# Attention with a gated low-rank layer on eight cores: the last four heads by halves of the tokens, with output tiles beside the second half

### Which function is being tuned?

```python
xn = layernorm(x)
q, k, v = xn @ Wq.T, xn @ Wk.T, xn @ Wv.T          # heads of 128, each K/V head shared by 4 Q heads
q, k = rope(q), rope(k)
attn = softmax(where(causal, q @ k.T / sqrt(128), -1e9))
s = (attn @ v).reshape(B, S, 4096) @ Wo.T
logits = xn @ Wr.T                                 # 4 experts, the two largest kept
gates = softmax(top2(logits))
delta = sum_e gates_e * (xn @ A_e.T) @ B_e.T       # rank 16
out = x + s * silu(delta)
```

### What was edited?

The last group of heads (28 to 31) is projected and attended first for tokens 0 to 1023, then for tokens 1024 to 2047, so its four Q weight blocks are loaded twice. The packing of steps is gone: one step per slot up to step 704, then 8 steps in 9 slots. The last 58 slots with steps lie beside output tiles. These are reordered: blocks 0 to 6 for the first two `c`, then blocks 0 to 6 for the last two, then the rest; the first seven Wo blocks are therefore loaded twice as well. The last two heads are kept on chip (before: one), and 14 or so tiles instead of 8 have their gate made with Exp and Ln. There are 5 probability buffers `pr` instead of 6; the gates get two buffers of their own, and `sg` is one buffer.

```diff
+LG = NKV - 1
+LH = 4 * LG
+for _g in range(LG):
+    OBS += [("Q", _g, 0), ("Q", _g, 1), ("K", _g + 1, 0), ("Q", _g, 2), ("Q", _g, 3), ("V", _g + 1, 0)]
+NFULL = len(OBS)
+OBS += [("Q", LG, _n) for _half in (0, 1) for _n in range(4)]
+NOB = len(OBS)
-PU = [(o, c) for c in range(NC) for o in (0, 1)] + [(o, c) for o in range(2, NOB) for c in range(NC)]
+PU = [(o, c) for c in range(NC) for o in (0, 1)] + [(o, c) for o in range(2, NFULL) for c in range(NC)]
+PU += [(NFULL + 4 * _half + _n, 2 * _half + _c) for _half in (0, 1) for _n in range(4) for _c in (0, 1)]
-UNITS = [(h, j) for h in range(NQH) for j in range(4)]
+UNITS = [(h, j) for h in range(LH) for j in range(4)]
+UNITS += [(h, 2 * _half + _c) for _half in (0, 1) for h in range(LH, NQH) for _c in (0, 1)]
+KEPT_HEADS = 2
-NP = 6
+NP = 5
-FAST, SLOW, SLOW_SLOTS = 680, 744, 40
+FAST = 24 * LH + 32
 def slot_of(s):
-    if s < FAST:
-        return FIRST_SLOT + s
-    if s < SLOW:
-        return FIRST_SLOT + FAST + ((s - FAST) * SLOW_SLOTS + 63) // 64
-    return FIRST_SLOT + FAST + SLOW_SLOTS + s - SLOW
+    return FIRST_SLOT + s + max(0, s - FAST) // 8
-TILES = [(nb, c) for c in range(NC) for nb in (0, 1)] + [(nb, c) for nb in range(2, 32) for c in range(NC)]
+EARLY = 7
+TILES = [(nb, c) for nb in range(EARLY) for c in (0, 1)] + [(nb, c) for nb in range(EARLY) for c in (2, 3)]
+TILES += [(nb, c) for nb in range(EARLY, 32) for c in range(NC)]
+WO_NB = [*range(EARLY), *range(EARLY), *range(EARLY, 32)]
+BLOCKS = [("P", p) for p in range(NPU)] + [("T", k) for k in range(NT)]
...
     def pool_load_o(g, c):
-        n = 4 * (NQH - 2) + c + 1
+        n = STORE_OF[(NQH - KEPT_HEADS - 1, c)] + 1
         g.wait_ge(d_ost[0], 16 * ((n + 1) // 2))
         g.wait_ge(d_ost[1], 16 * (n // 2))
-        g.wait_ge(s_proj, NPU - NC + c + 1)
+        g.wait_ge(s_proj, PU_OF[(("Q", LG, 3), c)] + 1)
-        g.dma_start(xn[c][:, 0:31 * TC],
+        g.dma_start(xn[c][:, 0:(NQH - KEPT_HEADS) * TC],
...
-        for o in range(3, NOB):
+        for o in range(3, NOB - 2):
             pool_load_w(g, o)
-        pool_load_wo(g, 0)
-        for c in range(NC - 1):
-            pool_load_o(g, c)
-        pool_load_wo(g, 1)
-        pool_load_o(g, NC - 1)
-        for nb in range(2, 32):
-            pool_load_wo(g, nb)
+        pool_load_o(g, 0)
+        pool_load_w(g, NOB - 2)
+        pool_load_w(g, NOB - 1)
+        pool_load_o(g, 1)
+        for w in range(4):
+            pool_load_wo(g, w)
+        pool_load_o(g, 2)
+        pool_load_wo(g, 4)
+        pool_load_o(g, 3)
+        for w in range(5, len(WO_NB)):
+            pool_load_wo(g, w)
```

More of the change, by code:

```diff
@@ L22 @@
 NC = S // TC
-NOB = NQH + 2 * NKV
+NWB = NQH + 2 * NKV
 INV_H = 1.0 / H
@@ L41 @@
 PU_OF = {(OBS[o], c): p for p, (o, c) in enumerate(PU)}
-NSLOT = 4 * NPU
 START = 2 * NC
@@ L48, in ob_block @@
     return {"Q": 4 * g + n, "K": NQH + g, "V": NQH + NKV + g}[kind]
+UNITS = [(h, j) for h in range(LH) for j in range(4)]
+UNITS += [(h, 2 * _half + _c) for _half in (0, 1) for h in range(LH, NQH) for _c in (0, 1)]
+UNIT_OF = {x: u for u, x in enumerate(UNITS)}
+KEPT_HEADS = 2
+STORED = [x for x in UNITS if x[0] < NQH - KEPT_HEADS]
+STORE_OF = {x: n for n, x in enumerate(STORED)}
 CHUNKS = []
-for _h in range(NQH):
-    for _i in range(16):
+for _h, _j in UNITS:
+    for _i in range(4 * _j, 4 * _j + 4):
         if _i < 8:
@@ L95 @@
 OEV_AT = {LAST_CHUNK[x] + PV_LAG: u for u, x in enumerate(UNITS)}
[L96 to L99, removed]
-TILES = [(nb, c) for c in range(NC) for nb in (0, 1)] + [(nb, c) for nb in range(2, 32) for c in range(NC)]
-NT = len(TILES)
[L105 to L112, removed]
+EARLY = 7
+TILES = [(nb, c) for nb in range(EARLY) for c in (0, 1)] + [(nb, c) for nb in range(EARLY) for c in (2, 3)]
+TILES += [(nb, c) for nb in range(EARLY, 32) for c in range(NC)]
+NT = len(TILES)
+WO_NB = [*range(EARLY), *range(EARLY), *range(EARLY, 32)]
+TILE_W = [nb if k < 2 * EARLY else nb + EARLY for k, (nb, c) in enumerate(TILES)]
+LAST_TILE = {w: k for k, w in enumerate(TILE_W)}
+FIRST_OF_C = {}
+for _k, (_nb, _c) in enumerate(TILES):
+    FIRST_OF_C.setdefault(_c, _k)
+BLOCKS = [("P", p) for p in range(NPU)] + [("T", k) for k in range(NT)]
+PU_BLOCK = {n: b for b, (kind, n) in enumerate(BLOCKS) if kind == "P"}
+TILE_BLOCK = {n: b for b, (kind, n) in enumerate(BLOCKS) if kind == "T"}
+END_SLOT = 4 * len(BLOCKS)
+DELTA_AT = {4 * b - 3: k for k, b in TILE_BLOCK.items()}
+NTAIL = sum(x <= max(STEPS) for x in DELTA_AT)
+TAIL_GATE_AT = {4 * TILE_BLOCK[k] - 2: k for k in range(NTAIL)}
+OUT_AT = {4 * b + 4: k for k, b in TILE_BLOCK.items()}
+for _h, _j in UNITS:
+    _s = LAST_CHUNK[(_h, _j)]
+    assert slot_of(_s + 1 - 4 * (1 if _j < 2 else 2)) >= 4 * PU_BLOCK[PU_OF[(("Q", _h // 4, _h % 4), _j)]] + 7
+    assert _h < NQH - 1 or slot_of(_s + PV_LAG) < 4 * TILE_BLOCK[FIRST_OF_C[_j]] + 4
+    assert _h < NQH - KEPT_HEADS or slot_of(_s + PV_LAG) >= 4 * PU_BLOCK[PU_OF[(("Q", LG, 3), _j)]] + 4
 MAX_CNT, MIN_CNT, EA_CNT, CMB_CNT = [], [], [], []
@@ L145, in build_nc @@
     xT = nc.dram_tensor("xT", [H, S], F32, kind="ExternalInput")
-    Wblk = nc.dram_tensor("Wblk", [NOB, 128, 4096], F32, kind="ExternalInput")
+    Wblk = nc.dram_tensor("Wblk", [NWB, 128, 4096], F32, kind="ExternalInput")
     Wo_blk = nc.dram_tensor("Wo_blk", [32, 128, 4096], F32, kind="ExternalInput")
@@ L193, in build_nc @@
             ost = [sb(p1b, f"ost{i}", [128, TC], BF16) for i in range(2)]
+            gt3 = [sb(p1b, f"gt{i}", [128, TC], BF16) for i in range(2)]
+            sg = sb(p1b, "sg", [128, TC], F32)
         with ExitStack() as p0:
@@ L229, in build_nc @@
         outst = [sb(p3, f"outst{i}", [128, TC], F32) for i in range(2)]
[L230 to L233, removed]
+    wb = [wg[0], wg[1], wgx]
     def psums(*shapes):
@@ L253, in build_nc @@
     d_wk = sem("d_wk")
-    d_w = [sem(f"d_w{i}") for i in range(2)]
-    d_wo = [sem(f"d_wo{i}") for i in range(3)]
+    d_w = [sem(f"d_w{i}") for i in range(3)]
     d_ost = [sem(f"d_ost{i}") for i in range(2)]
@@ L296, in wait_weights, with wo_loads, wait_bank @@
             e.wait_ge(d_w[o % 2], 16 * ((o + 1) // 2))
+    def wo_loads(w):
+        return w // 3 + 1 + (NOB // 2 - 1, NOB // 2, 0)[w % 3]
+    def wait_bank(e, b):
+        kind, n = BLOCKS[b]
+        if kind == "T":
+            e.wait_ge(s_mul, n + 1)
+        elif n >= START and OBS[PU[n][0]][0] == "V":
+            e.wait_ge(s_vev, VT_CNT[n])
+        else:
+            wait_evicted(e, n)
     def pe_column_sums(t):
@@ L356, in pe_eighth @@
         if k == 0 and x == 0:
-            if c == 0:
+            if c == (2 if o >= NOB - 4 else 0):
                 wait_weights(t, o)
             if p >= 2:
[L360 to L363, removed]
+                wait_bank(t, PU_BLOCK[p] - 2)
             if p >= START and o == 2:
@@ L366, in pe_eighth @@
         for hb in range(8 * k + 4 * x, 8 * k + 4 * x + 4):
-            mm = t.matmul(p_pr[p % 2][:], weights(o)[:, hb * 128:(hb + 1) * 128], xn[c][:, hb * TC:(hb + 1) * TC],
+            mm = t.matmul(p_pr[PU_BLOCK[p] % 2][:], weights(o)[:, hb * 128:(hb + 1) * 128], xn[c][:, hb * TC:(hb + 1) * TC],
                           start=(hb == 0), stop=(hb == NHB - 1))
@@ L429, in pe_scores @@
         h, i, b, nb, end = CHUNKS[s]
-        g, qi = h // 4, 4 * h + i // 4
+        g, qi = h // 4, UNIT_OF[(h, i // 4)]
         if s == 0:
@@ L457, in pe_values @@
         if r == 0 and b == 0:
-            u = 4 * h + j
+            u = UNIT_OF[(h, j)]
             if u >= 1:
@@ L473, in pe_delta @@
             t.wait_ge(s_mid2, NC)
[L474 to L478, removed]
+        wait_bank(t, TILE_BLOCK[k] - 2)
+        t.matmul(p_pr[TILE_BLOCK[k] % 2][:], bcat[:, nb * 128:(nb + 1) * 128], mids[:, c * TC:(c + 1) * TC],
                  start=True, stop=True).then_inc(s_dl, 1)
@@ L484, in pe_output @@
             t.wait_ge(s_gate, k + 1)
-            t.wait_ge(d_wo[nb % 3], 16 * (nb // 3 + 1))
-            if nb == 0:
+            t.wait_ge(d_w[TILE_W[k] % 3], 16 * wo_loads(TILE_W[k]))
+            if k == FIRST_OF_C[c]:
                 t.wait_ge(d_o[c], 16)
         for h in range(8 * q + 4 * x, 8 * q + 4 * x + 4):
-            if nb == 0 and h == NQH - 1:
-                t.wait_ge(s_oev, 4 * NQH - NC + c + 1)
-            mm = t.matmul(p_pr[k % 2][:], wo[nb % 3][:, h * 128:(h + 1) * 128], xn[c][:, h * TC:(h + 1) * TC],
+            if k == FIRST_OF_C[c] and h >= NQH - KEPT_HEADS:
+                t.wait_ge(s_oev, UNIT_OF[(h, c)] + 1)
+            mm = t.matmul(p_pr[TILE_BLOCK[k] % 2][:], wb[TILE_W[k] % 3][:, h * 128:(h + 1) * 128], xn[c][:, h * TC:(h + 1) * TC],
                           start=(h == 0), stop=(h == NQH - 1))
@@ L496, in pe_dense @@
     def pe_dense(t, sl, x):
[L498 to L501, removed]
+        kind, n = BLOCKS[sl // 4]
+        if kind == "P":
+            pe_eighth(t, n, sl % 4, x)
+        else:
+            pe_output(t, n, sl % 4, x)
     def pe_program(t):
```

(72 more changed lines are left out.)

### What did one profiled run look like?

The page is one execution under the profiler, slowest core; times in us unless marked ns, Lnnn a source line. Parts: engine busy times, 40 slices in busy tenths (PEclk is TensorE's granted clock), DMA queues, the critical chain, the costliest instruction groups (busy, mean ns, idle before and its releaser), DMA issues.

```text
span 2919.7 us, 53560 instructions; the slowest of 8 cores (2887.3 to 2919.7 us)
## 1 busy us (share of the span) xinstructions
PE 2788.8 (96%) x16968; PEld 1442.1 (49%) x17296; DVE 1791.3 (61%) x4165; ACT 1024.9 (35%) x2266; POOL 71.0 (2%) x126
## 2 busy tenths in 40 slices
PE   6999999999999999999999998847999999999999
PEld 4645555555555555555555554423444444444444
DVE  2688888888888888878878888835112111211121
ACT  0034555555455555545545555524100000000000
POOL 3000000000000000000000000000000000000000
PEclk9999999999999999999999999978999999999999
DMA  9947676666666767666676666798444444444342
GB/s 159 153 75 119 118 119 121 117 117 116 118 119 117 121 109 118 115 115 120 116 121 116 118 117 116 157 177 173 116 116 103 121 105 113 116 108 117 101 116 72
DMA packets 654132, 348.68 MB, mean 119 GB/s; under 512 B 589920, under 2 KB 605920, under 8 KB 642912
## 3 DMA queue, kind: packets, MB, share of 16 engines
q1 hardware_dynamic: 636640, 226.10, 40.5%
q0 software_dynamic: 17216, 119.13, 22.5%
HBM read 255.55 MB, written 49.81 MB: 105 GB/s over the span
## 4 chain that ended last, share of the span: by engine, by line
PE 88%; DMA 5%; DVE 3%; issue 2%; ACT 1%; SPq 1%; POOL 0%; DVEq 0%; ACTq 0%; POOLq 0%
PE pp L367 41%; PE pp L491 29%; PE p_o L464 7%; PE ps L444 7%; DMA ptt<-pr 3%; DMA wg<-Wblk 1%; PE pp L478 1%; ACT pr L577 1%; DVE negm L865 1%; PE pg L329 1%; SPq L978 1%; PE prt L330 0%; DVE ps L863 0%; DVE pr L852 0%; PE pv L382 0%
## 5 line engine op out<-in xcount | busy, mean ns | idle before, releaser
L367 PE MATMUL pp<-xn,wg 128*128 128x512 bf16 x5812 | 1402.9, 380 | 11.7 <-DVE qraw L663 2.3
L367 PEld LDWEIGHTS pp<-xn,wg 128*128 128x128 bf16 x6016 | 557.6, 98 | 536.2 <-issue 10.0
L865 DVE TENSOR_REDUCE negm<-ps 128x1 f32<-128x1024 f32 (+7 forms) x768 | 701.3, 913 | 109.7 <-PE ps L444 45.9
L491 PE MATMUL pp<-xn,wg 128*128 128x512 bf16 x2761 | 629.0, 381 | 3.7 <-issue 0.4
L577 ACT ACTIVATE pr<-ps,negm 128x1024 bf16<-128x1024 f32 (+7 forms) x512 | 474.4, 927 | 440.1 <-DVE negm L865 341.6
L887 DVE TENSOR_TENSOR outst<-pp,ost 128x512 f32<-128x512 f32 x128 | 88.5, 691 | 681.8 <-PE pp L491 670.7
L491 PEld LDWEIGHTS pp<-xn,wg 128*128 128x128 bf16 x2816 | 275.9, 98 | 330.0 <-issue 6.6
L444 PE MATMUL ps<-kt,qring 128*128 128x512 bf16 (+3 forms) x1257 | 357.1, 348 | 48.8 <-ACT pr L577 46.7
L464 PE MATMUL p_o<-ptt,vt 128*128 128x128 bf16 x4352 | 370.1, 220 | 29.7 <-DMA ptt<-pr 16.8
L464 PEld LDWEIGHTS p_o<-ptt,vt 128*128 128x128 bf16 x4352 | 301.2, 98 | 173.7 <-issue 35.6
L611 ACT ACTIVATE ost<-pp 128x512 bf16<-128x512 f32 x120 | 71.7, 597 | 775.2 <-PE pp L478 755.9
(11 more groups left out here) (93 smaller groups left out, 1142.6 us busy)
## 6 DMA issues: line engine op xcount, KB each, us to landing
wg<-Wblk POOLq DMA_DIRECT2D x47, 1024.0 KB, 9.0
xs<-xT SPq DMA_DIRECT2D x128, 256.0 KB, 3.9
outT<-outst SPq DMA_DIRECT2D x128, 256.0 KB, 2.7
wg<-Wo_blk POOLq DMA_DIRECT2D x22, 1024.0 KB, 9.3
xn<-xC POOLq DMA_DIRECT2D x32, 512.0 KB, 64.7
OTs<-ost SPq DMA_DIRECT2D x124, 128.0 KB, 2.4
xn<-OTs POOLq DMA_DIRECT2D x4, 3968.0 KB, 17.5
ptt<-pr SPq DMA_TRANSPOSE x768, 3.2
```

The lines of the kernel that those rows point to most:

```text
L367: mm = t.matmul(p_pr[p % 2][:], weights(o)[:, hb * 128:(hb + 1) * 128], xn[c][:, hb * TC:(hb + 1) * TC], start=(hb == 0), stop=(hb == NHB ...
L491: mm = t.matmul(p_pr[k % 2][:], wo[nb % 3][:, h * 128:(h + 1) * 128], xn[c][:, h * TC:(h + 1) * TC], start=(h == 0), stop=(h == NQH - 1))
L865: v.tensor_reduce(negm[:, k:k + 1], p_s[PS_OF[s]][:, 0:nb * 128], AX.X, ALU.max, negate=True).then_inc(s_max, 1)
```

### How long did it take before?

| | |
|---|---|
| time, median of 3 runs | 2922.02 us (2909.79 to 2922.55) |
| the profiled execution | 2921.21 us, span of its slowest core 2919.7 us |
| spans of the 8 cores | 2887.3 to 2919.7 us, granted TensorE clock 0.987 to 0.993 |
| TensorE matmuls | 2788.8 us busy (96%) |
| VectorE, ScalarE | 1791.3 us (61%), 1024.9 us (35%) |
| DMA, mean over the span | 119 GB/s |

### What did the forecast say?

TensorE was taken to bound the kernel until the last heads, where 93 us could be won. Packing 16, plus reloads and clock 26, minus 5 for loads and buffer, gave 37 us gained: 2884 us, range 2857 to 2912.

### Faster or slower?

Slower: a run takes 2.0% more time than it did.

The kernel became slower. It takes 2972.88 us (median of 4 runs, 2968.97 to 2996.45) against 2922.28 us; the ratio of the runs is 1.0204, with a 95% interval of 1.0131 to 1.0278. The profiled execution took 2996.45 us, the span of its slowest core 2994.9 us. That core is an outlier: the others lie between 2949.0 and 2962.7 us. The median of the eight spans is 2953.9 us, against 2895.2 us before, so that a usual core is 59 us longer.

A forecast was written before the change was run, and what follows sets the result against it.

The forecast's parts named there:

- perhaps 5 us: Whole kernel: eleven more 1 MB loads, each at twice the former pace, and one probability buffer fewer add perhaps 5 us.
- five steps of distance hide it: Steady stretch: a transpose hold of up to 10.8 us beside a weight load cost TensorE nothing.
- its way to the other side: Five buffers: some 45 weight-load holds, 2 us each, reach TensorE; four reloads cost 20 to 30 us each; 2945 us; slower 0.07.
- The packing: From 1780 to 1880 us, 64 attention steps in 40 slots left TensorE 16.4 us idle; removing it should return nearly all.
- The reloads: Last heads: four reloads hold transposes 13 to 30 us each, about 10 hidden; roughly 10 lost at each, 40 in all.
- The 76 us: Old kernel, 1880 to 2010 us: 60 us TensorE idle as reloads hold transposes, plus 16 us for the lower clock.
- Eleven more 1 MB loads: Extra loads, each at twice the former pace; together with one probability buffer fewer they add perhaps 5 us.
- The clock: Last heads: TensorE's lower granted clock costs 10 us after the change, against 16 us before.

### Why was the prediction wrong?

The change lost 51 us (2922.28 to 2972.88 us, ratio 1.0204) where 2884 us and a gain of 37 were forecast. **The main cause is the sixth probability buffer, given up to make room.** The old kernel with five buffers and nothing else changed takes 2970.80 us (ratio 1.0208), and the changed kernel with six takes 2909.86 us (ratio 0.9979). All that was moved in the last heads comes to nothing measurable beside that one line.

**The failed step: the buffer was put down, together with eleven more weight loads, as "perhaps 5 us".** It costs about 60: the median core's span is 59 us longer with five buffers in the old order and 68 us longer in the new one, and of these 68 us, 31 are idle time from 300 to 1700 us, 19 idle time in the last heads and 4 the clock there. The prediction reasoned that a transpose held 10.8 us by a weight load cost TensorE nothing in the old kernel, and that five steps of distance hide it. That was true of six buffers only. The exponential of step `s` writes the buffer that the transpose of step `s - NP` reads (`NP` is the number of buffers), and the scores of step `s` wait for the exponential of about step `s-2`, through two large score buffers. With six buffers the scores therefore depend on the transpose of step `s-8`, which the product with V waits for in that slot anyway. With five they depend on that of step `s-7`. One step takes 2.36 us (593 transposes from 300 to 1700 us). The product with V comes five steps behind the issue of its transpose, by an estimate 11.8 us. In the old kernel cores 1, 3 and 6, whose transposes took 10.3 to 10.6 us at the longest, were idle for 0.0 to 0.4 us from 300 to 1700 us, and cores 0, 5 and 7, with 11.9 to 12.8 us, for 2.6 to 4.3 us (in the traces of cores 2 and 4 some matmuls are missing): six buffers were just enough. By way of a fifth buffer the distance is one step less, about 9.4 us. From 300 to 1700 us ScalarE's wait for transposes rose from 32 to 137 us on one core, and TensorE's idle time from 3 to 35 us on the median core, over some 37 weight loads: just under 1 us for each. In the old kernel with five buffers and the weight loads cut to a quarter, the idle time there is 0 us and the whole time is level with the kernel before (ratio 1.0018), so it is the loads' holds that the buffer had covered. Beside the four reloads the missing buffer costs in any case: with the weight loads cut, 62 us stay idle in the last heads of the old kernel with five buffers, where it had 50 with six.

The prediction had this as its way to the other side, with 2945 us. The mechanism was right and its chance, 7%, was too small. Its terms do not give its time: some 45 holds of 2 us each would be 90 us by themselves, and what was measured is just under 1 us each. The sign was in the rows read: a hold of 10.8 us was close to the margin. What was not counted is the number of steps between a reader and the writer that has to wait for it, before and after.

**The packing, whose 16 us "should nearly all return": right.** With the reloads cut to one head, the stretch from 1780 to 1880 us has 16 us idle in the old order and none in the new, and the whole kernel is about 24 us shorter by the median core's span. With whole reloads, two of which fall into that stretch in the new order, 17 us are idle there.

**The reloads, put at 40 us and 10 for the clock instead of 76: wrong in direction.** The 76 us were read from the slowest core, which was an outlier with holds of 32 us. On the median core the reloads cost 35 us before (34 against 11 us idle with and without them, the rest clock). In the new order they cost 52 us. What is shown of the reason is that more weight loads go in the same queue there (on one ordinary core each of the four reloads has one within 0.7 us, where in the old order only the fourth has one within 1.1 us and the third one 7 us behind it), and that with those loads cut to a quarter the holds fell from 20 to 14 us and the time by 33 us. The old order with its own neighbours cut was not run, so that how the 17 us between the orders divide is not shown. They took back what the packing gave, and the order of work as such was a draw.

**Eleven more 1 MB loads within the same 5 us: wrong.** Together with the other weight loads of the last heads they account for about 30 of the idle and slow microseconds there. They cost this beside the reloads and hardly by themselves: with whole weight loads and the reloads cut to one head 12 us were idle in the last heads. They were judged by their number, and not by where in the queue they stand.

The clock was put at 10 us in the new order and cost 17 with six buffers and 21 with five. Where TensorE was busy 9.7 to 12.3 of 20 us beside a hold (the new order with six buffers, one core), the granted clock was 0.74 to 0.85, a mean of the levels of 1.2 and 2.4 GHz; it was 0.90 to 1.00 in the next 20 us, where the engine was busy for 18 to 20, and 1.00 behind that. In the kernel before it adds 12 us to the idle time.

The Trainium skill's page "DMA: Bandwidth & Descriptors", section "Queues, rings and completion order", says that an SDMA engine takes turns between its queues packet by packet. The trace agrees: in 10 us of a reload (the new order with six buffers, one core) the reload's queue got 129 packets and the transposes' queue 136. The turns are by packets and not by bytes, and here that is the whole trouble: 129 packets of the reload are 3.69 MB and 136 of the transposes 0.03 MB, where the transposes alone moved 2094 packets in 2 us. So a transpose that overlaps a reload lands with the reload's end, 14 us behind its start where the reload is alone and 20 us where a weight load stands next to it, instead of after its usual 3.2 us. One thing does not fit this: from 1860 to 1863 us, beside the weight load at the start of the same hold, 60 packets of the copies ran and none of the transposes, though two had been issued; its cause stays open.

### What carries over to other kernels?

Before a buffer is given up, count for each ring the steps between a write and the release that it waits for, add the stages behind it, and compare the shortest such path with the longest transfer in the trace; a ring that shows no wait at its consumer can be exactly at its limit. Judge a stretch by the median of the cores and not only by the slowest one, whose holds may be an outlier's. A large transfer that holds up short ones costs more where the compute is in lockstep with the short ones, and more again when another transfer stands beside it in its queue. Look at the size of its packets beside theirs; the weight loads cut to a quarter had packets of a quarter of the size too, and whether the same bytes in smaller packets would hold the transposes less was not run.

### What did the runs show of the hardware?

On one core a reload took 47.3 us in the changed kernel where the other cores' took 12.7 to 30.9 us, and that core was 32 us longer than the next: here the spread of single large transfers set the time of the slowest core.
